# A factorization network on eight cores: feature copies made by one-hot matmuls on the chip in place of transfers through memory

## The chip, the cores and the metric

One Trainium2 chip, all 8 of its cores, in two dies (cores 0 to 3 and 4 to 7). The batch of 2048 samples is split, 256 to a core; all weights and tables are given to every core. The metric is the device time of the slowest core in microseconds.

## The reference, cut to what matters

```python
e = jnp.stack([tbl_f[ids[:, f]] for f in range(39)], axis=1)   # (2048, 39, 32); written out in full there
conv1 = einsum('bid,bjd,ijk->bkd', e, e, W1)                   # W1: (39, 39, 128)
hidden1, final1 = conv1[:, :64], conv1[:, 64:]
conv2 = einsum('bid,bjd,ijk->bkd', e, hidden1, W2)             # W2: (39, 64, 128)
z = sum(concatenate([final1, conv2], axis=1), axis=2)          # over d: (2048, 192)
h = relu(concatenate([z, dense_ctx], axis=1) @ W_top1 + b_top1)
h = relu(h @ W_top2 + b_top2)
y = h @ W_top3
```

The 39 tables have 1,000 to 125,000 rows of 32 numbers. `hidden1` needs, for each sample, all products of two features, element by element in d. `final1` and `conv2` are summed over d, so Gram matrices (feature against feature, feature against hidden row) serve for them.

## The kernel before, in words

**Layout.** A core's 256 samples are 4 groups (q) of 64 places; 64 places are cut into six chunks, `PLACES = [10, 10, 12, 12, 12, 8]`, and for the small tables and the last layers into two tiles of 32 places (128 samples).

**Look-up.** The 32 larger tables are gathered by GpSimd, one indirect DMA per place (L352), into `emb_main`. The 7 tables of 1,000 rows are looked up by one-hot matmuls: VectorE splits the table into three bf16 parts (L665), makes the ones (L657), TensorE's `look_up(tile)` multiplies (L473, 56 bf16 matmuls a tile), and VectorE adds the three parts (`add_parts`, L671). `hot_looked` counts the banks that are done; VectorE waits for it in `add_parts`, ScalarE ahead of clearing the arena (L552).

**Copies of the features.** Products of pairs need feature rows side by side. Each partition row stands for a feature i and one of three rotations (117 rows), and five copies of x, each turned round the ring of 39 features by `ROTATION`, are made through memory: the gathered rows are spilled to the DRAM tensor `xt` (L265 on SyncE or ScalarE, L254 for the small tables), and SyncE fetches each copy back in up to three transfers (L310, 14 a chunk), and once more by group for the transposes (L317). The copies are double-buffered; fetches for chunk c wait for the last product of chunk c-2.

**Products and hidden rows.** VectorE multiplies copy u by copy v (L606, one instruction for each of seven `PRODUCTS` a chunk) into a ring of three blocks. TensorE's `hidden_step` (L372) multiplies each block by the pair weights: 8 float32 matmuls, two halves by four groups q, each 32 columns wide, the four of a half in different column groups of the array. They add up over the seven steps in `hidden[chunk % 2]`.

**Gram matrices.** When a chunk's seven steps are done, VectorE turns the hidden rows (`turn_hidden`, L627), and TensorE multiplies, a place at a time (`gram_group`, L392), the turned rows by a block-diagonal `xdiag` that ScalarE spreads (`spread_x`, L528). A chunk has two groups of places. ScalarE copies each group out of PSUM (`gram_copy`, L506, ten passes a group). Group j of chunk c-1 stands behind hidden step `GRAM_STEPS[j]` (1 and 2) of chunk c; group 1 uses the other chunk's hidden banks.

**The end.** `final_sums` (L410, L413) of the first tile lie between the steps of the last chunk, then come the last two Gram groups, the second tile's sums and the three top layers (L428, L429, L447, L460).

The order on each engine is written out by hand; each engine works through its own list and waits on semaphores. VectorE is two products ahead of TensorE's steps (`AHEAD`).

Of the kernel before, what the change touches and what calls it, by code (L numbers as in the profile page):

```python
# [18 lines left out]
F = 39  # L28
# [3 lines left out]

Q = 4
PLACES = [10, 10, 12, 12, 12, 8]
# [3 lines left out]
SLICE = MOST * D  # L38
COLS = Q * SLICE
TILES = BC // P  # L40
TILE_PLACES = P // Q
SPARE = CHUNKS % 2
ACT_SPILLS = [1, 2, 3]
TILE_OF = [first // TILE_PLACES for first in FIRST[:-1]]
TILE_ENDS = [FIRST.index(TILE_PLACES * (t + 1)) for t in range(TILES)]


# [9 lines left out]
HOT_COLS = TILES * HOT_C * REST * P  # L57
COPY_COLS = max(COLS, HOT_COLS // 2 // 4)
# [4 lines left out]
THIRDS = 3  # L63
ROWS = THIRDS * F
PRODUCTS = [(0, 4), (0, 1), (0, 2), (1, 2), (0, 3), (1, 3), (2, 3)]
STEPS = len(PRODUCTS)
LAST = STEPS - 1
ROTATION = [(0, 0, 0), (1, 2, 5), (4, 10, 12), (15, 19, 18)]
LEFT, = set(range(1, F // 2 + 1)) - {min((ROTATION[v][g] - ROTATION[u][g]) % F, (ROTATION[u][g] - ROTATION[v][g]) % F)
                                     for u, v in PRODUCTS if v < 4 for g in range(THIRDS)}  # L70
ROTATION.append((0, LEFT))
COPIES = len(ROTATION)
COPY_USES = [[t for t, uv in enumerate(PRODUCTS) if u in uv] for u in range(COPIES)]
LOAD_ORDER = sorted(range(COPIES), key=lambda u: COPY_USES[u][0])
AGAIN = -(-max(map(max, ROTATION)) // Q) * Q
XROWS = F + AGAIN
# [39 lines left out]

HIDDEN_BANK = [0, 4]
GRAM_BANK = 2
SUMS_BANK = 6


# [9 lines left out]
def build(nc, main_table, rest_tables, all_ids, rest_ids, pairs, finals, layers, dense, xt, y_out):  # L131
    with ExitStack() as ctx:
# [12 lines left out]
        emb_rest = sb("emb_rest", [P, TILES, REST * D], F32)  # L145
        turned = sb("turned", [P, FIRST[-1], GS + 1], F32)
        copies = sb("copies", [P, 2 * COPIES, COPY_COLS], F32)
        x_copy = [[copies[0:ROWS, COPIES * s + u, :] for s in range(2)] for u in range(COPIES)]
        blocks = sb("blocks", [P, RING, COLS], F32)
# [11 lines left out]
        w_pairs = sb("w_pairs", [P, STEPS, HID], F32)  # L161

        w_mirrored = blocks[:, :, :].rearrange("p a b -> p (a b)")[0:ROWS, 0:STEPS * HID].rearrange("p (t k) -> p t k", t=STEPS)

        hot_ones = copies[0:HOT_P, COPIES:COPIES + 4, :].rearrange("p a b -> p (a b)").bitcast(BF16)[:, 0:HOT_COLS]
        hot_ones = hot_ones.rearrange("p (t c n s) -> p t c n s", t=TILES, c=HOT_C, n=REST)
# [6 lines left out]
        zero = sb("zero", [P, 1], F32)  # L173
        z_conv2 = sb("z_conv2", [P, BC], F32)
        z_rest = sb("z_rest", [FIN1 + DENSE, BC], F32)

        act1, act2 = [copies[:, COPIES * SPARE + u, 0:n // P * BC].rearrange("p (m b) -> p m b", b=BC) for u, n in enumerate((T1, T2))]
        y_row = copies[0:1, COPIES * SPARE + 2, 0:BC]
        fin_half = copies[0:FIN1, COPIES * SPARE + 3, 0:P]

        psum = ctx.enter_context(nc.psum_tensor("psum", [P, 8, 512], F32))
        hidden = [psum[:, HIDDEN_BANK[s]:HIDDEN_BANK[s] + HALVES, :] for s in range(2)]
        gram = psum[:, GRAM_BANK:GRAM_BANK + 2, :]

        hot_rows = [hidden[tile][:, :, 0:5 * SPLITS * D].rearrange("p b (n s d) -> p b n s d", n=5, s=SPLITS) for tile in range(TILES)]
# [9 lines left out]
        ones_ready = sem("ones_ready")  # L195
        hot_split = sem("hot_split")
        hot_looked = sem("hot_looked")
        rest_found = sem("rest_found")
        main_spilled = [sem(f"main_spilled{c}") for c in range(CHUNKS)]
        again_spilled = [sem(f"again_spilled{c}") for c in range(CHUNKS)]  # L200
        rest_spilled = [sem(f"rest_spilled{t}") for t in range(TILES)]
        x_by_group = [sem(f"x_by_group{c}") for c in range(CHUNKS)]
        copied = [[sem(f"copied{u}_{s}") for s in range(2)] for u in range(COPIES)]
# [8 lines left out]
        thirds_cleared = sem("thirds_cleared")  # L212
        xt_ready = sem("xt_ready")
        multiplied = sem("multiplied")
# [21 lines left out]
        def gram_banks(chunk, j):  # L236
            return hidden[chunk % 2] if j == 1 else gram
# [7 lines left out]
        def columns(chunk):  # L245

            first, last = FIRST[chunk] * D, FIRST[chunk + 1] * D
            at = TILE_OF[chunk] * TILE_PLACES * D
            return slice(first, last), slice(first - at, last - at)

        def spill_rest(engine, tile):

            engine.wait_ge(rest_found, len(HOT_BANKS) * (tile + 1))
            engine.dma_start(xt[tile, MAIN:F].rearrange("f q n -> f (q n)").rearrange("f (s d) -> s f d", d=D),  # L254
                             emb_rest[:, tile, :].rearrange("s (f d) -> s f d", d=D)).then_inc(rest_spilled[tile], 16)

        def spills(c):

            return (0, MAIN, main_spilled[c]), (F, AGAIN, again_spilled[c])

        def spill_main(engine, c, first, some, spilled):

            engine.wait_ge(main_gathered[c], 16 * PLACES[c])
            cols, in_tile = columns(c)
            engine.dma_start(xt[TILE_OF[c], first:first + some, :, in_tile].rearrange("f q n -> (f q) n"),  # L265
                             emb_main[0:some * Q, cols]).then_inc(spilled, 16)

        def copy_of(chunk, u):

            return x_copy[u][chunk % 2][:, 0:Q * PLACES[chunk] * D]  # L270
# [22 lines left out]
        def _(sp):  # L293
            def load_copies(c):
                sp.wait_ge(rest_spilled[TILE_OF[c]], 16)
                sp.wait_ge(main_spilled[c], 16)
                if c < 2:
                    sp.wait_ge(thirds_cleared, c + 1)
                for n, v in enumerate(LOAD_ORDER):
                    if c == 1 and n == 0:  # L300

                        sp.wait_ge(hot_looked, TILES * len(HOT_BANKS))
                    if n == 1:

                        sp.wait_ge(again_spilled[c], 16)
                    if c >= 2:

                        sp.wait_ge(multiplied, steps_done(c - 2, COPY_USES[v][-1]))
                    for g, r in enumerate(ROTATION[v]):
                        sp.dma_start(copy_of(c, v)[g::THIRDS, :].rearrange("f (q n) -> f q n", q=Q),  # L310
                                     xt[TILE_OF[c], r:r + F, :, columns(c)[1]]).then_inc(copied[v][c % 2], 16)

            def load_by_group(c):

                cols, in_tile = columns(c)
                for q in range(Q):
                    sp.dma_start(emb_main[MAIN * q:MAIN * (q + 1), cols], xt[TILE_OF[c], 0:MAIN, q, in_tile]  # L317
                                 ).then_inc(x_by_group[c], 16)
# [9 lines left out]
            for c in range(CHUNKS):  # L328
                if c == 0:
                    spill_rest(sp, 0)  # L330
                    for first, some, spilled in spills(c):
                        spill_main(sp, c, first, some, spilled)
# [465 lines left out]
```

## Time and profile before

| | us |
|---|---|
| median of 3 runs | 253.18 |
| lowest, highest | 252.98, 270.71 |
| span of the profiled execution (its slowest core, 5) | 248.4 |
| spans of the cores | 189.1 to 248.4 |
| busy: PE, DVE, ACT, POOL | 117.9, 94.7, 60.8, 62.0 |

PE is TensorE, PEld its weight loads, DVE VectorE, ACT ScalarE, POOL GpSimd, SP SyncE; a trailing q means the queue of the engine that issues DMAs. The page gives the span of the profiled execution and no time of its own beside it; what lies around the span is taken as the 4.8 us from it to the median. Spans run from the first to the last instruction of a core. L352 is line 352 of the kernel printed above. A float32 matmul leaves two records, a bf16 matmul one.

### The profile page before, as it was taken

What the parts mean: (1) busy time and instruction counts of PE and PEld (TensorE: products, weight loads), DVE (VectorE), ACT (ScalarE), POOL (GpSimd) and SP (SyncE); (2) the same over time, 40 slices, a digit from 0 to 9 for tenths busy, and PEclk for the clock granted to TensorE, in tenths of its full rate; (3) what the DMA queues carried; (4) which work ended last, traced back from release to release, by engine and by line L of the source; (5) the groups of instructions that cost most, each with busy time, mean ns of one, the idle gap of its engine ahead of it and who ended that gap; (6) DMA issues with size and microseconds to landing.
All of it is one profiled execution on the core that took longest, in us unless ns stands there. A gap on an engine that the chain in (4) does not pass through costs nothing.

```text
span 248.4 us, 2779 instructions; the slowest of 8 cores (189.1 to 248.4 us)
## 1 busy us (share of the span) xinstructions
PE 117.9 (47%) x1112; PEld 67.7 (27%) x1112; DVE 94.7 (38%) x118; ACT 60.8 (24%) x152; POOL 62.0 (25%) x68
## 2 busy tenths in 40 slices
PE   0006110000000001536879247767975993999796
PEld 0005000000000001411244014312621531787796
DVE  0527000000000016027969222487957955722403
ACT  8100000000000000400309201561680490392601
POOL 4778777777777100000000000000000000000000
PEclk9999655555555555755999956799995897799999
DMA  4696001210000002578997877789289455700000
GB/s 79 146 242 226 13 13 15 13 15 14 13 13 13 5 0 61 157 191 235 233 241 142 162 167 124 117 240 249 91 232 230 128 159 159 238 3 0 3 0 3
DMA packets 22567, 27.22 MB, mean 110 GB/s; under 512 B 4772, under 2 KB 22042, under 8 KB 22298
## 3 DMA queue, kind: packets, MB, share of 16 engines
q1 hardware_dynamic: 18874, 24.97, 40.3%
q0 software_dynamic: 2048, 1.05, 3.8%
q10 hardware_dynamic: 1632, 1.02, 1.3%
q8 instruction: 9, 0.15, 0.3%
q14 instruction: 4, 0.03, 0.1%
HBM read 25.10 MB, written 1.93 MB: 109 GB/s over the span
## 4 chain that ended last, share of the span: by engine, by line
another core or an unknown queue 29%; DMA 25%; SPq 22%; PE 15%; DVE 6%; issue 3%; DVEq 0%
SPq L310 19%; DMA copies<-xt 13%; DMA arena<-in_rest_tables 6%; DMA xt<-emb_main 6%; PE psum L410 4%; PE psum L372 3%; PE psum L392 3%; SPq L317 3%; DVE blocks L606 2%; DVE arena L665 2%; PE psum L447 2%; PE psum L413 1%; PE psum L429 1%; PE psum L428 1%
## 5 line engine op out<-in xcount | busy, mean ns | idle before, releaser
L606 DVE TENSOR_TENSOR blocks<-copies 117x1536 f32<-117x1536 f32 (+2 forms) x42 | 64.9, 1575 | 49.9 <-DMA copies<-xt 44.7
L372 PE MATMUL psum<-blocks,w_pairs 117*32 117x384 f32 (+2 forms) x672 | 66.2, 532 | 35.6 <-DVE blocks L606 35.4
L352 POOL DMA_INDIRECT emb_main<-in_main_table,rows_main x64 | 61.8, 965 | 19.6 <-issue 17.0
L473 PE MATMUL psum<-arena,copies 125*128 125x96 bf16 x112 | 10.8, 264 | 91.7 <-DVE copies L657 56.3
L506 ACT ACTIVATE arena<-psum 32x240 f32<-32x240 f32 (+5 forms) x116 | 36.1, 311 | 54.8 <-PE psum L392 53.5
L372 PEld LDWEIGHTS psum<-blocks,w_pairs 117*32 117x32 f32 x672 | 20.9, 122 | 73.6 <-issue 40.2
L473 PEld LDWEIGHTS psum<-arena,copies 125*128 125x128 bf16 x112 | 8.7, 133 | 93.7 <-DVE copies L657 57.8
L671 DVE TENSOR_REDUCE emb_rest<-psum 128x160 f32<-128x480 f32 (+1 forms) x4 | 1.9, 502 | 71.1 <-remote 71.1
L552 ACT ACTIVATE arena<-zero 128x3328 f32<-128x3328 f32 x1 | 3.0, 2976 | 95.6 <-PE psum L473 95.6
L392 PE MATMUL psum<-xdiag,turned 128*103 128x156 f32 x128 | 21.3, 319 | 0.0
L392 PEld LDWEIGHTS psum<-xdiag,turned 128*103 128x103 f32 x128 | 18.5, 182 | 7.8 <-issue 6.7
L528 ACT ACTIVATE xdiag<-turned 32x468 f32<-32x468 f32 (+2 forms) x24 | 13.3, 554 | 19.1 <-DVE turned L593 16.5
L410 PE MATMUL psum<-arena,weights 128*128 128x128 f32 x80 | 9.9, 278 | 1.3 <-issue 1.3
L410 PEld LDWEIGHTS psum<-arena,weights 128*128 128x128 f32 x80 | 9.3, 192 | 2.3 <-issue 2.3
L627 DVE STREAM_TRANSPOSE turned<-psum 128x384 f32<-128x384 f32 (+2 forms) x12 | 5.8, 518 | 4.9 <-PE psum L372 4.9
L657 DVE TENSOR_SCALAR copies<-arena,row_number 125x640 bf16<-125x640 int16 (+2 forms) x24 | 7.3, 381 | 0.0
L665 DVE TENSOR_TENSOR arena<-arena 125x1280 f32<-125x1280 f32 (+1 forms) x4 | 4.4, 1090 | 6.4 <-DMA arena<-in_rest_tables 6.4
L620 DVE TENSOR_SCALAR copies<-psum,weights 128x128 f32<-128x128 f32 x9 | 2.8, 347 | 4.2 <-PE psum L447 2.5
L447 PE MATMUL psum<-copies,weights 128*128 128x128 f32 x32 | 4.0, 278 | 0.0
L447 PEld LDWEIGHTS psum<-copies,weights 128*128 128x128 f32 x32 | 3.7, 192 | 0.2 <-issue 0.2
L634 DVE TENSOR_TENSOR z_rest<-psum,copies 64x128 f32<-64x128 f32 x2 | 0.6, 283 | 8.1 <-ACT z_conv L536 8.1
L547 ACT ACTIVATE copies<-zero 117x1792 f32<-117x1792 f32 x2 | 3.3, 1688 | 0.0
(28 smaller groups left out, 33.5 us busy)
## 6 DMA issues: line engine op xcount, KB each, us to landing
copies<-xt SPq DMA_DIRECT2D x42, 234.0 KB
copies<-xt SPq DMA_DIRECT2D x28, 195.0 KB
copies<-xt SPq DMA_DIRECT2D x14, 156.0 KB
weights<-in_finals SPq DMA_DIRECT2D x1, 1728.0 KB
weights<-in_layers SPq DMA_DIRECT2D x1, 1028.0 KB, 5.0
emb_main<-in_main_table,rows_main POOLq DMA_INDIRECT x64
arena<-in_rest_ids SPq DMA_DIRECT2D x2, 448.0 KB, 5.9
arena<-in_rest_tables SPq DMA_DIRECT2D x1, 875.0 KB
```

Of the source, the lines that this page charges most:

```text
L310: sp.dma_start(copy_of(c, v)[g::THIRDS, :].rearrange("f (q n) -> f q n", q=Q), xt[TILE_OF[c], r:r + F, :, columns(c)[1]]).then_inc(copied[ ...
L317: sp.dma_start(emb_main[MAIN * q:MAIN * (q + 1), cols], xt[TILE_OF[c], 0:MAIN, q, in_tile]).then_inc(x_by_group[c], 16)
L352: pool.indirect_dma_start(out=emb_main[:, at * D:(at + 1) * D], out_offset=None, in_=main_table, in_offset=bass.IndirectOffsetOnAxis(ap=ro ...
L372: mm = nc.tensor.matmul(hidden[chunk % 2][32 * q:32 * q + 32, half, 0:width], w_pairs[0:ROWS, t, half * HALF_HID:(half + 1) * HALF_HID], b ...
L392: mm = nc.tensor.matmul(gram_banks(chunk, j)[0:GS, bank, at:at + GM], turned[:, FIRST[chunk] + place, 0:GS], xdiag[:, place, :], start=Tru ...
L410: nc.tensor.matmul(fin_conv2[:, cols], w_fin2[:, n, :], gram2[:, n, cols], start=(n == 0), stop=(n == FH - 1))
L447: mm = nc.tensor.matmul(out[m], wt2[:, c, m * P:(m + 1) * P], act1[:, c, tile_columns(tile)], start=(c == 0), stop=(c == T1 // P - 1))
L473: mm = nc.tensor.matmul(hot_rows[tile][:, bank, n - tables.start], hot_ones[:, tile, c, n, :], hot_upper[:, :, n, c, :], start=(c == 0), s ...
L506: return nc.scalar.activation(out[:, :, cols].rearrange("p h (u b) -> p h u b", u=2), g[rows, features], ACT.Copy)
L528: op = nc.scalar.activation(xdiag[rows, places, q * F:(q + 1) * F], turned[rows, FIRST[chunk] + places.start:FIRST[chunk] + places.stop, H ...
L606: nc.vector.tensor_tensor(blocks[0:ROWS, (n - 1) % RING, 0:Q * PLACES[chunk] * D], copy_of(chunk, u), copy_of(chunk, v), ALU.mult).then_in ...
L665: nc.vector.tensor_tensor(hot_parts[:, s + 1, tables], hot_parts[:, s, tables], hot_upper[:, s, tables], ALU.subtract).then_inc(hot_split, 1)
```

## The change

The DRAM tensor, the spills, the fetches and the reloads go, and the copies are made by TensorE and ScalarE:

- **Pairs.** The 741 pairs of features are covered by 127 quadruples in place of rotations; a partition row is a quadruple, copy u holds its u-th feature. Four copies instead of five, seven products as before: (0,0), (0,1), (0,2), (1,2), (0,3), (1,3), (2,3). The first step's matmuls use 64 rows for each half; the others all 128.
- **Layout.** The gathered rows stand by group (partition 32 q + feature), so that the transpose for `xdiag` needs no reload.
- **Selections.** For each chunk VectorE makes what is left of the float32 rows after their upper half (`left_main`), and of that again (`last_main`): three bf16 parts. TensorE adds them up with a one-hot matrix `select`, 32 rows (one group q) at a time, into four PSUM banks, 16 bf16 matmuls a copy; ScalarE copies the four banks to SBUF in one pass. The small tables' parts come from the look-up's PSUM by transposes (`turn_rest`).
- **Order.** Chunks of 12, 12, 8, 12, 12, 8 places. `hidden` has one pair of banks instead of two. Gram groups stand behind steps 1 and 3, selections behind steps 2, 3, 4, 5 (chunk 0: 5, 5, 6, 6), `prepare` of the next chunk behind step 1 (chunk 0: 4).
- **Ring.** Copies lie in six slots; a copy's slot comes free with the last product that reads the copy six before.

The core of the diff:

```diff
-PLACES = [10, 10, 12, 12, 12, 8]
+PLACES = [12, 12, 8, 12, 12, 8]
-GRAM_STEPS = [1, 2, 4]
+SELECT_AFTER = [[5, 5, 6, 6]] + [[2, 3, 4, 5]] * (CHUNKS - 1)
+PREPARE_AT = [4] + [1] * (CHUNKS - 1)
+GRAM_STEPS = [1, 3, 6]
-HIDDEN_BANK = [0, 4]
+HIDDEN_BANK = 0
 GRAM_BANK = 2
+SELECT_BANK = 4
@@ TensorE
+            def select_copy(chunk, u):
+                n = COPIES * chunk + u
+                cols = columns(chunk)
+                width = PLACES[chunk] * D
+                if n == 0:
+                    pe.wait_ge(select_ready, 1)
+                if n:
+                    pe.wait_ge(copied, n)
+                if u == 0:
+                    pe.wait_ge(main_ready, chunk + 1)
...
+                for part, moving in enumerate((upper, middle, last_main[:, cols], rest)):
+                    if u == 0 and part == SPLITS:
+                        pe.wait_ge(rest_ready, TILE_OF[chunk] + 1)
+                    for q in range(Q):
+                        rows = slice(32 * q, 32 * q + 32)
+                        mm = nc.tensor.matmul(selected[:, q, 0:width], select[rows, part // SPLITS, u, :], moving[rows, :],
+                                              start=(part == 0), stop=(part == SPLITS))
+                mm.then_inc(copy_selected, 1)
@@ ScalarE
+            def copy_out(chunk, u):
+                n = COPIES * chunk + u
+                act.wait_ge(copy_selected, n + 1)
...
+                if n >= SLOTS:
+                    old, v = divmod(n - SLOTS, COPIES)
+                    act.wait_ge(multiplied, steps_done(old, COPY_USES[v][-1]))
+                nc.scalar.activation(copy_of(chunk, u).rearrange("p (q n) -> p q n", q=Q),
+                                     selected[:, :, 0:PLACES[chunk] * D], ACT.Copy).then_inc(copied, 1)
             for chunk in range(CHUNKS):
+                for t in range(STEPS):
+                    if chunk and t in GRAM_STEPS[0:len(GROUPS[chunk - 1])]:
+                        j = GRAM_STEPS.index(t)
+                        gram_copy(chunk - 1, j)
+                        if j == 1:
+                            spread_x(chunk, 0)
...
+                    if chunk < CHUNKS - 1:
+                        for u in range(COPIES):
+                            if SELECT_AFTER[chunk][u] == t:
+                                copy_out(chunk + 1, u)
@@ VectorE
+            def prepare(chunk):
+                cols = columns(chunk)
+                dve.wait_ge(main_gathered[chunk], 16 * PLACES[chunk])
+                nc.vector.tensor_tensor(left_main[:, cols], emb_main[:, cols], halves_of(emb_main[:, cols]), ALU.subtract).then_inc(main_left, 1)
+                nc.vector.transpose(turned[:, FIRST[chunk]:FIRST[chunk + 1], HID:HID + MAIN],
+                                    emb_main[:, cols].rearrange("p (r d) -> p r d", d=D)).then_inc(xt_ready, 1)
+                dve.wait_ge(main_left, chunk + 1)
+                nc.vector.tensor_tensor(last_main[:, cols], left_main[:, cols], halves_of(left_main[:, cols]), ALU.subtract).then_inc(main_ready, 1)
...
             cast_indices(1)
-            add_parts(0)
             ones(1, slice(0, REST), range(HOT_C))
+            dve.wait_ge(rest_cleared, 1)
+            turn_rest(0)
+            prepare(0)
```

## Rows read from the trace of the kernel before

**Rows 1.** Spans and granted clock of the cores and dies
```profile
core 5: 248.4 us, clock 0.766
...
die 0 (median of its cores): 197.4 us, clock 0.825
die 1 (median of its cores): 239.9 us, clock 0.772
```
**Rows 2.** Timeline of core 0, 19 to 33 us, TensorE: start, duration, group
```profile
19.49 4.66 PE L473 MATMUL psum<-arena,copies 125*128 125x96 bf16 x56 [19.49 <-DVE arena L665]
27.51 4.66 PE L473 MATMUL psum<-arena,copies 125*128 125x96 bf16 x56 [3.35 <-DVE copies L657]
```
**Rows 3.** Timeline of core 5, 0 to 100 us
```profile
19.91 3.94 PE L473 MATMUL psum<-arena,copies 125*128 125x96 bf16 x44 [19.91 <-issue]
...
41.87 0.24 PE L473 MATMUL psum<-arena,copies 125*128 125x96 bf16 x1 [2.67 <-issue]
...
87.07 0.66 DVE L671 TENSOR_REDUCE emb_rest<-psum 128x160 f32<-128x480 f32 x1 [63.79 <-remote]
95.06 0.36 DVE L671 TENSOR_REDUCE emb_rest<-psum 128x64 f32<-128x192 f32 x1 [7.33 <-remote]
```
**Rows 4.** Timeline of core 4, 84 to 95 us, TensorE
```profile
84.20 0.24 PE L473 MATMUL psum<-arena,copies 125*128 125x96 bf16 x1 [2.56 <-issue]
87.00 0.24 PE L473 MATMUL psum<-arena,copies 125*128 125x96 bf16 x1 [2.56 <-issue]
...
92.60 2.88 PE L372 MATMUL psum<-blocks,w_pairs 117*32 117x320 f32 x7 [0.46 <-issue]
```
**Rows 5.** Stages of core 5: busy us (records) of each engine, PEclk, DMA share, GB/s
```profile
22.70:95.00 72.30, 3.84 (x24) 1.83 (x21) 1.24 (x3) 0.00 (x0) 46.15 (x49) 0.53 0.11 14
...
107.60:208.00 100.40, 70.85 (x648) 29.56 (x648) 64.03 (x53) 36.99 (x100) 0.00 (x0) 0.84 0.75 181
...
230.80:248.40 17.60, 14.40 (x136) 13.37 (x134) 4.55 (x14) 4.45 (x17) 0.00 (x0) 1.00 0.01 2
```
**Rows 6.** Timeline of core 5, VectorE, first products of first and last chunk
```profile
107.65 1.49 DVE L606 TENSOR_TENSOR blocks<-copies 117x1280 f32<-117x1280 f32 x1 [8.80 <-DMA copies<-xt]
...
207.61 1.23 DVE L606 TENSOR_TENSOR blocks<-copies 117x1024 f32<-117x1024 f32 x1 [5.05 <-DMA copies<-xt]
```
**Rows 7.** The page's costliest groups: busy us, mean ns | idle before, releaser
```profile
L606 DVE TENSOR_TENSOR blocks<-copies 117x1536 f32<-117x1536 f32 (+2 forms) x42 | 64.9, 1575 | 49.9 <-DMA copies<-xt 44.7
```
**Rows 8.** Groups of instructions of core 5 by form, same columns
```profile
L372 PE MATMUL psum<-blocks,w_pairs 117*32 117x384 f32 x336 | 36.7, 573 | 19.6 <-DVE blocks L606 19.6
L606 DVE TENSOR_TENSOR blocks<-copies 117x1536 f32<-117x1536 f32 x21 | 36.2, 1754 | 25.4 <-DMA copies<-xt 24.7 <-PE psum L372 0.6
...
L506 ACT ACTIVATE arena<-psum 64x480 f32<-64x480 f32 x8 | 4.5, 565 | 50.0 <-PE psum L392 49.9
...
L587 DVE STREAM_TRANSPOSE turned<-emb_main 128x384 f32<-128x384 f32 x3 | 1.7, 573 | 0.0
...
L671 DVE TENSOR_REDUCE emb_rest<-psum 128x160 f32<-128x480 f32 x2 | 1.3, 654 | 63.8 <-remote 63.8
...
L506 ACT ACTIVATE arena<-psum 64x304 f32<-64x304 f32 x2 | 0.8, 416 | 0.0
```
**Rows 9.** Timeline of core 0, 126 to 156 us: one chunk's pieces
```profile
136.20 1.04 DVE L627 STREAM_TRANSPOSE turned<-psum 128x384 f32<-128x384 f32 x2
...
142.05 1.50 PE L372 MATMUL psum<-blocks,w_pairs 117*32 117x384 f32 x16
142.16 6.90 ACT L506 ACTIVATE arena<-psum 64x480 f32<-64x480 f32 x20 [13.91 <-PE psum L392]
...
143.48 1.84 PE L392 MATMUL psum<-xdiag,turned 128*103 128x156 f32 x12
...
149.08 2.43 ACT L528 ACTIVATE xdiag<-turned 32x468 f32<-32x468 f32 x4
```
**Rows 10.** Timeline of core 5, 207 to 249 us: Gram groups of the end
```profile
212.55 2.78 PE L392 MATMUL psum<-xdiag,turned 128*103 128x156 f32 x12
...
228.37 2.37 PE L392 MATMUL psum<-xdiag,turned 128*103 128x156 f32 x16
```

More of the change, by code:

```diff
@@ new lines, in led_by_all, with place @@
+def led_by_all(quads, half):
+    leader = {}
+    def place(want, seen):
+        for n, quad in enumerate(quads):
+            if want[0] in quad and n not in seen:
+                seen.add(n)
+                if n not in leader or place(leader[n], seen):
+                    leader[n] = want
+                    return True
+        return False
+    for side in range(2):
+        for f in range(F):
+            place((f, side), set())
+    rows = [[], []]
+    for n, quad in enumerate(quads):
+        if n in leader:
+            f, side = leader[n]
+            rows[side].append((f,) + tuple(x for x in quad if x != f))
+    for n, quad in enumerate(quads):
+        if n not in leader:
+            rows[len(rows[0]) >= half].append(quad)
+    return rows[0] + rows[1]
@@ L66 @@
+HALF_ROWS = P // 2
+ROW_FEATURES = led_by_all(quadruples(), HALF_ROWS)
+COPIES = 4
+PRODUCTS = [(0, 0), (0, 1), (0, 2), (1, 2), (0, 3), (1, 3), (2, 3)]
 STEPS = len(PRODUCTS)
 LAST = STEPS - 1
[L68 to L72, printed above, removed]
@@ L236, in gram_banks @@
         def gram_banks(chunk, j):
-            return hidden[chunk % 2] if j == 1 else gram
+            return hidden if chunk == CHUNKS - 1 and j == 1 else gram
         def gram_places(chunk, j):
@@ L245, in columns @@
         def columns(chunk):
[L247 to L266, printed above, removed]
+            return slice(FIRST[chunk] * D, FIRST[chunk + 1] * D)
         def copy_of(chunk, u):
-            return x_copy[u][chunk % 2][:, 0:Q * PLACES[chunk] * D]
+            return copies[:, slot_of(chunk, u), 0:Q * PLACES[chunk] * D]
         def tile_columns(tile):
@@ L293, in _ @@
         def _(sp):
[L294 to L318, printed above, removed]
             sp.dma_start(ids[:, :], all_ids).then_inc(ids_loaded, 16)
@@ L554, in spill @@
-            def spill(c):
-                for first, some, spilled in spills(c):
-                    spill_main(act, c, first, some, spilled)
-            spill(ACT_SPILLS[0])
-            spill_rest(act, 1)
+            act.wait_ge(select_loaded, 16)
+            nc.scalar.activation(select[:, :, :, :].rearrange("p a u m -> p (a u m)"), select_words, ACT.Copy).then_inc(select_ready, 1)
+            for u in range(COPIES):
+                copy_out(0, u)
+            for tile in range(TILES):
+                act.wait_ge(hot_looked[tile], len(HOT_BANKS))
@@ L706, in _ @@
                         multiply(of, step)
+                    if chunk < CHUNKS - 1 and t == PREPARE_AT[chunk]:
+                        prepare(chunk + 1)
             turn_hidden(CHUNKS - 1)
```

283 lines of the change are left out of this document (163 added, 120 removed).

## The prediction

> **What bounds the kernel now.** I read the spans of the cores first. Die 0 ends after a median of 197.4 us, die 1 after 239.9, and the slowest, core 5, after 248.4 at a mean granted clock of 0.766 [rows 1]. The kernel gives every core the same work, so the question is where die 1 loses some 45 us.
>
> The timelines answer it. On core 0 the look-ups of the small tables (L473) are two clean runs of 56 matmuls, 4.66 us each [rows 2]. On core 5 the first 44 pass at that pace; of the other 12 the last issues at 41.87 us, and VectorE, which waits for the 40th, sums its first bank at 87.07 and the second at 95.06 [rows 3]. On core 4, which got through the first look-up undisturbed, the second one crawls at one matmul per 2.8 us, and the first rows at a normal pace come after 92 us [rows 4]. So from about 23 to 95 us TensorE on all four cores of die 1 does next to nothing: 24 matmuls in 72.3 us on core 5, with DMA at 11% [rows 5]. Nothing the program waits for explains it: weights and tables are in, GpSimd's gathers run on. What holds TensorE, no row shows; that it lets go of cores 4 and 5 within 3 us of one another does show. I call it the hold. The page's 248.4 us lie 4.8 us under the median of the runs, 253.18. I take these 4.8 us as what lies around the span, so the hold is in the timed runs as well.
>
> After the hold the copies bound the kernel. On core 5 the first product starts at 107.65 us and the first of the last chunk at 207.61 [rows 6]; over the whole span VectorE's products wait 44.7 us for the copies that SyncE fetches back from memory, against 64.9 us of products [rows 7], while the 16 DMA engines are 75% busy in this stage [rows 5]. The last Gram group ends at 230.74 (228.37 + 2.37 [rows 10]), and 17.7 us of top layers follow, at a full clock [rows 5].
>
> **The change, part by part.** *Removed:* the spills (L254, L265), the 84 copy transfers (L310), the reloads by group (L317), and with them the 44.7 us of waiting [rows 7]. SyncE's queue keeps loads only, and they are long done.
>
> *The hold.* Nothing of the change comes ahead of 23 us: the ids, the gathers, the table split and the first look-up are as before, so I leave the hold as it is and core 5's second bank at 95.1. VectorE then turns the looked-up rows: two transposes out of PSUM, one of 1024 columns, one sum. At 0.57 us for 384 columns and about 1.07 ns for each more, and with the sum near the 0.65 us row [rows 8], that is 3.2 us. The two subtractions and the transpose of `prepare` are 0.55 + 0.57 + 0.55 = 1.7 us by the same slope, so `main_ready` comes at 100.0. The second look-up's 4.66 us (the casting of its ones is ahead of the wait now) lie beside that. A first selection and copy, 3.0 us (below), put the first product at 103.2: 4.5 us earlier than now.
>
> *One copy.* Each of the 24 copies is 16 bf16 matmuls of 32 rows over 384 (or 256) columns, and one ScalarE pass of 1536 (1024) columns out of four banks. ScalarE reads 480 PSUM columns in 565 ns and 304 in 416 [rows 8]: 0.85 ns a column and 158 ns fixed, so 1.46 us (1.03). For the selection, 384 columns at 2.4 GHz are 160 ns. If the four row groups run side by side, as the four column groups of L372 do (a step of 8 float32 matmuls, 16 records of 573 ns, takes 1.50 us [rows 8, 9]), it is 0.64 us; one after another 2.56. The weight loads bound it too: 128 bf16 columns and a 96-column matmul go at 83 ns a pair [rows 2], 16 of them 1.3 us. I take 1.3 us, as those are the only bf16 matmuls shown, and keep 0.7 and 2.6. With the handoffs a copy alone is 3.0 us.
>
> The Trainium skill (TensorE: Matmul & The Clock Gate, Part 3) measured four row tiles of 512 columns at 3.07 times the serial pace; by that, an estimate, a selection is 2.56 / 3.07 = 0.83 us and the sum below comes 6 us lower. The traces here hold no row-tiled matmul. Against the change speaks its TensorEngine Tiling (Array Packing), Key Properties: a change of the tiling mode drains the array. Here L372's column tiles and the full-width L392 follow one another with no gap that shows (142.05 + 1.50 against a start at 143.48 [rows 9]), so eight more changes a chunk are counted at nothing.
>
> *The chain of one chunk.* ScalarE has one order: Gram copy, copy 0, Gram copy, spread, copies 1, 2, 3. PSUM holds one selected copy and one Gram group at a time, so TensorE's next selection waits for `copied`, and behind it on TensorE stand the products' steps. From one filled first Gram group to the next, with 12 places on both sides: Gram copy 3.45 (6.90 for two), second Gram group 1.84 and a handoff of 0.1, with copy 0 beside it; Gram copy 3.45; spread 2.43; copy 1, 1.46; selection 2, 1.4 with handoff; copy 2, 1.46; selection 3, 1.4; step 6, 1.5; turning the hidden rows 1.04 and a handoff; steps 0 and 1, 2.8; Gram group 1.9 [rows 9]. That is 24.3 us, of which ScalarE works 15. Where a neighbour has 8 places, narrower copies, steps, spreads or Gram groups take 1.7 us off; that is so in each of the four cycles: 4 x 22.6 = 90.4 us. VectorE's work, 7 x 1.75 [rows 8] plus about 2.8 for 12 places, is 15 us and is hidden, and so are its two new subtractions.
>
> *Start and end.* Chunk 0 has four copies one after another (9.0 us to the last), the second tile's turning on VectorE (3.2), four products (7.0), and `prepare` only behind them (1.7): the first selection of chunk 1 starts 20 us after the first product. Its four copies with step 6 between, steps 0 and 1 and the Gram group end 35 us after the first product. The end, from the fourth chunk's first Gram group to the last group, is as now: 215.33 to 230.74, 15.4 us [rows 10]. The top layers stay 17.7.
>
> *Clock.* Those durations are at the high level. The mean granted clock after the hold was 0.84 [rows 5], some 30% of the time at 1.2 GHz, and TensorE's pieces on this chain are about 60 us. The new chain leaves it idle in stretches of 4 to 5 us a chunk as well. At 0.84 they would be 11 us longer; I add 7.
>
> Sum: 103.2 + 35 + 90.4 + 15.4 + 7 + 17.7 = 268.7 us of span, and 4.8 around it: 273.5. The stage from first product to last Gram group, 123.1 us now, becomes 148: the transfers were slow but ran beside everything, and their place is taken by a chain through ScalarE that nothing runs beside.
>
> **Rivals.**
> - *The hold goes (205 us).* Die 1 behaves like die 0. For it: one program, and die 0 shows nothing of it [rows 1, 2]. Against: it stands in the median, and it begins in work that is not changed. Then the ones are ready at 26, `prepare` at 31, the first product at 34: 34 + 148 + 17.7 + 4.8 = 205.
> - *The hold stays, and the copies hide (236 us).* If ScalarE's and TensorE's pieces overlap so that VectorE sets the pace, the stage is its own work, 64.9 us of products [rows 7] and some 21 of turns and subtractions, with 25 for the waits of chunk 0 and the last steps: 103.2 + 111 + 17.7 + 4.8 = 236. For it: all three engines have about 15 us of work a chunk. Against: the order of ScalarE above.
> - *The hold grows (300 us or more).* The new program hands TensorE the second look-up at once and selections behind it, all inside the hold. If what holds it lets records through rather than counts time, 56 more matmuls at core 4's 2.8 us or core 5's pace come before the first copy: 30 us and more on top. For it: the crawl's even pace. Against: the common end on cores 4 and 5, which had got to different work.
> - *The row tiles run one after another.* 1.3 us more for each selection on the chain, 11 in all with the start: 288 us. A part of the forecast's own range.
>
> **How the numbers follow.** The forecast, hold as it is and a chain through ScalarE: 0.48, own range 255 (selections 0.7, clock full, ScalarE's passes 10% cheaper) to 290, of which 0.06 lies within 2%. The hold goes: 0.27, all faster. Copies hide: 0.10, 0.08 faster and 0.02 the same. The hold grows: 0.15, slower. Faster 0.35, same 0.08, slower 0.57; 2% is about what a measurement of this kernel can tell from no change. The range must take in the case without a hold, so it is wide: 198 to 293 leaves out the lower end of that case and most of the last.
>
> **What would show it.** In the new profile: L473's crawl on die 1 between 23 and 95 us and a first product near 103; ScalarE's copy passes near 1.46 us; selections between 0.7 and 2.6 us for 16 matmuls; first products of neighbouring chunks 22 to 25 us apart; waits of TensorE for ScalarE of 4 to 5 us before selection 2. The forecast is wrong if all eight cores end near 200 us, if chunks follow at 18 us or less, or if the first product comes after 110 us.

## The result, and the profile after

| | before | after |
|---|---|---|
| median of 4 runs, us | 253.92 | 261.75 |
| lowest to highest, us | 252.98 to 270.71 | 260.29 to 263.67 |
| profiled execution, us | | 261.3, span 259.5 |

The changed kernel is slower: ratio 1.032, 95% interval 1.022 to 1.042. The kernel before's run of 270.71 us fell in a slower state in which some executions on this chip run, and the ratio is taken from runs outside it. The forecast was slower too, but by 8.0% (273.5), more than double what came. The 12.2 us between forecast and profiled run are taken apart below.

The spans of the cores, beside [rows 1]:

```profile
core 0: 189.3 us, clock 0.901
...
core 5: 258.4 us, clock 0.941
...
core 7: 259.5 us, clock 0.947
die 0 (median of its cores): 191.9 us, clock 0.893
die 1 (median of its cores): 257.4 us, clock 0.944
```

The two dies went opposite ways. Die 0 is 5.5 us faster than before (197.4), die 1 17.5 us slower (239.9). So the change is not simply worse; something makes it worse on the die that ends last.

The page's busy line, chain and costliest groups; the first group answers to [rows 7]:

```profile
PE 136.7 (53%) x1496; PEld 72.7 (28%) x1496; DVE 105.1 (40%) x133; ACT 89.9 (35%) x175; POOL 62.6 (24%) x68
...
DMA packets 4130, 6.96 MB, mean 27 GB/s; under 512 B 1302, under 2 KB 3474, under 8 KB 3858
...
PE 35%; another core or an unknown queue 26%; ACT 16%; DVE 12%; DMA 6%; issue 4%; SPq 0%; DVEq 0%
...
L669 DVE TENSOR_TENSOR blocks<-copies 128x1536 f32<-128x1536 f32 (+1 forms) x42 | 65.0, 1572 | 50.3 <-PE psum L392 40.9
L544 ACT ACTIVATE copies<-psum 128x1536 f32<-128x1536 f32 (+1 forms) x24 | 31.4, 1309 | 108.0 <-PE psum L366 107.8
```

The products cost what they did (65.0 us for 42). They no longer wait 44.7 us for copies out of memory, but now wait 40.9 us for TensorE's steps: the wait was exchanged, not removed. The 26% of "another core or an unknown queue" is what the prediction calls the hold, the stretch from about 23 to 95 us in which TensorE of one die gets almost nothing through: the page finds no releaser in the program for it.

Timeline of core 7, TensorE and VectorE, beside [rows 3, 4]:

```profile
21.37 3.54 PE L499 MATMUL psum<-arena,copies 125*128 125x96 bf16 x42 [21.37 <-issue]
...
77.77 0.24 PE L499 MATMUL psum<-arena,copies 125*128 125x96 bf16 x1 [2.70 <-issue]
80.68 0.24 PE L499 MATMUL psum<-arena,copies 125*128 125x96 bf16 x1 [2.67 <-issue]
...
95.97 3.44 PE L499 MATMUL psum<-arena,copies 125*128 125x96 bf16 x41 [0.49 <-issue]
```

```profile
95.33 1.31 DVE L652 STREAM_TRANSPOSE rest_split<-psum 128x480 f32<-128x480 f32 x2 [67.56 <-remote]
...
103.29 1.76 DVE L669 TENSOR_TENSOR blocks<-copies 128x1536 f32<-128x1536 f32 x1 [2.70 <-ACT copies L544]
```

42 matmuls pass, then they come singly, most of the time one every 2.9 us, then the rest at a normal pace from 95 us. The hold is unchanged, and the first product starts at 103.29 us (forecast 103.2).

One chunk's chain on core 7, all engines, beside [rows 9]:

```profile
144.78 2.42 ACT L575 ACTIVATE xdiag<-turned 32x468 f32<-32x468 f32 x4
147.23 1.02 ACT L544 ACTIVATE copies<-psum 128x1024 f32<-128x1024 f32 x1
...
148.31 0.40 PE L366 MATMUL psum<-emb_main,select 32*128 32x256 bf16 x4 [5.04 <-ACT copies L544]
...
149.28 2.79 PE L392 MATMUL psum<-blocks,w_pairs 128*32 128x384 f32 x16
149.40 1.02 ACT L544 ACTIVATE copies<-psum 128x1024 f32<-128x1024 f32 x1 [1.15 <-PE psum L366]
...
152.61 1.50 PE L392 MATMUL psum<-blocks,w_pairs 128*32 128x384 f32 x16
```

TensorE stands 5.04 us for ScalarE's spread and copy pass before selection 2, and comes out of that wait slow: a step takes 2.79 us at 149.28 and 1.50 at 152.61. VectorE's next product then starts at 152.21, after 7.57 us. From the first product to the last Gram group (239.44 + 2.37 = 241.81) the stage is 138.5 us.

### The profile page after: what moved, and what is told of

Its sections match the earlier page's. It is cut to its first block, busy times and chain, and to the rows that moved or that the text cites. A ratio compares the mean times of both kernels' runs of the same rounds, so it can differ in the third digit from the quotient of the medians.

```text
span 259.5 us, 3482 instructions; the slowest of 8 cores (189.3 to 259.5 us)
## 1 busy us (share of the span) xinstructions
PE 136.7 (53%) x1496; PEld 72.7 (28%) x1496; DVE 105.1 (40%) x133; ACT 89.9 (35%) x175; POOL 62.6 (24%) x68
## 4 chain that ended last, share of the span: by engine, by line
PE 35%; another core or an unknown queue 26%; ACT 16%; DVE 12%; DMA 6%; issue 4%; SPq 0%; DVEq 0%
PE psum L392 12%; ACT arena L552 8%; PE psum L416 7%; PE psum L366 6%; DMA arena<-in_rest_tables 6%; ACT copies L544 5%; PE psum L435 4%; DVE blocks L669 4%; ACT xdiag L575 3%; DVE copies L721 2%; DVE arena L729 2%; PE psum L385 2%; PE psum L472 1%; DVE turned L690 1%
## 5 line engine op out<-in xcount | busy, mean ns | idle before, releaser
L669 DVE TENSOR_TENSOR blocks<-copies 128x1536 f32<-128x1536 f32 (+1 forms) x42 | 65.0, 1572 | 50.3 <-PE psum L392 40.9
L544 ACT ACTIVATE copies<-psum 128x1536 f32<-128x1536 f32 (+1 forms) x24 | 31.4, 1309 | 108.0 <-PE psum L366 107.8
L392 PE MATMUL psum<-blocks,w_pairs 128*32 128x384 f32 (+1 forms) x576 | 55.7, 513 | 0.3 <-DVE blocks L669 0.3
L366 PE MATMUL psum<-emb_main,select 32*128 32x384 bf16 (+1 forms) x96 | 9.5, 386 | 30.1 <-ACT copies L544 27.7
L392 PEld LDWEIGHTS psum<-blocks,w_pairs 128*32 128x32 f32 x576 | 16.3, 119 | 29.3 <-issue 24.4
L575 ACT ACTIVATE xdiag<-turned 32x468 f32<-32x468 f32 (+1 forms) x24 | 13.3, 554 | 0.4
L366 PE MATMUL psum<-rest_rows,select 32*128 32x384 bf16 (+1 forms) x96 | 9.6, 389 | 0.0
L690 DVE STREAM_TRANSPOSE turned<-psum 128x384 f32<-128x384 f32 (+1 forms) x12 | 6.3, 534 | 8.0 <-PE psum L392 7.8
L366 PE MATMUL psum<-left_main,select 32*128 32x384 bf16 (+1 forms) x96 | 9.4, 382 | 0.0
L366 PE MATMUL psum<-last_main,select 32*128 32x384 bf16 (+1 forms) x96 | 9.3, 377 | 0.0
```

Of the source, the lines that this page charges most:

```text
L366: mm = nc.tensor.matmul(selected[:, q, 0:width], select[rows, part // SPLITS, u, :], moving[rows, :], start=(part == 0), stop=(part == SPL ...
L392: mm = nc.tensor.matmul(hidden[32 * q:32 * q + 32, half, 0:width], w_pairs[:, t, half * HALF_HID:(half + 1) * HALF_HID], block_of[:, q * w ...
L544: nc.scalar.activation(copy_of(chunk, u).rearrange("p (q n) -> p q n", q=Q), selected[:, :, 0:PLACES[chunk] * D], ACT.Copy).then_inc(copie ...
L575: op = nc.scalar.activation(xdiag[rows, places, q * F:(q + 1) * F], turned[rows, FIRST[chunk] + places.start:FIRST[chunk] + places.stop, H ...
L669: nc.vector.tensor_tensor(blocks[:, (n - 1) % RING, 0:Q * PLACES[chunk] * D], copy_of(chunk, u), copy_of(chunk, v), ALU.mult).then_inc(mul ...
L690: nc.vector.transpose(turned[:, FIRST[chunk]:FIRST[chunk + 1], half * HALF_HID:(half + 1) * HALF_HID], hidden[:, half, 0:PLACES[chunk] * D ...
```

## The experiments

For e1 to e4 the theories were these. *Gathers:* gathers under way hold TensorE on one die. *Time:* the hold ends on its own near 95 us. *Burst:* the bf16 matmuls of the look-up set it off, and it lasts 70 us from there. After e4 the first was sharpened to the *pile:* gathers come faster than something on the held die can take them, and TensorE stands until what has piled up is gone. The other question is the sign: what the hold does to the kernel before, as against the chain alone. The runs were made on three chips; medians are set only against kernels of the same chip.

**e1, twelve gathers.** Only chunk 0 is gathered; the rows of the other chunks come in five plain transfers, so their features are not the ones asked for.

```diff
-            for c in range(CHUNKS):
+            for c in range(1):
                 for at in range(FIRST[c], FIRST[c + 1]):
                     pool.indirect_dma_start(
```

> The changed kernel with GpSimd's gathers for chunk 0 alone (12 of 64); the rows of the other 52 places come by five plain transfers of consecutive table rows, so they are the wrong features. Gathers hold TensorE on die 1: the last of 12 gathers is issued near 18 us, so no matmul crawls, die 1 ends like die 0, near 190 us. A hold counted in time from the start: L499 crawls on die 1 until 92 to 95 us all the same, and the slowest core ends near 259 us. A hold set off by the burst of bf16 matmuls of the look-up: it begins at 23 us all the same and lasts 70 us, 259 us.

Measured 194.47 us. Its spans:

```profile
die 0 (median of its cores): 189.8 us, clock 0.897
die 1 (median of its cores): 191.1 us, clock 0.889
```

The hold is gone with the gathers, so neither the time that has passed nor the burst makes it, as both are here as before. All eight cores end between 186.9 and 192.6 us.

**e2, TensorE after all gathers.** The wait stands ahead of the first look-up.

```diff
+            pe.wait_ge(main_gathered[CHUNKS - 1], 16 * PLACES[CHUNKS - 1])
             look_up(0)
             look_up(1)
```

> The changed kernel, TensorE waiting for all 64 gathers before its first look-up (near 82 to 88 us on die 1, later on die 0). Gathers hold TensorE: no crawl is left on die 1; the first product comes near 100 us there and the span near 250 to 258 us on both dies. Hold counted in time from the start: the first look-up, begun at 83 to 88 us, crawls until 95 us. Hold set off by the bf16 burst: it comes now, from 86 us on for 70 us, and the slowest core ends beyond 310 us.

Measured 262.45 us. TensorE's first rows, core 0 and then core 5:

```profile
85.88 7.55 PE L499 MATMUL psum<-arena,copies 125*128 125x96 bf16 x112 [85.88 <-DMA emb_main<-in_main_table,rows_main]
```

```profile
84.33 3.46 PE L499 MATMUL psum<-arena,copies 125*128 125x96 bf16 x41 [84.33 <-DMA emb_main<-in_main_table,rows_main]
89.59 0.24 PE L499 MATMUL psum<-arena,copies 125*128 125x96 bf16 x1 [1.80 <-issue]
...
95.42 4.63 PE L499 MATMUL psum<-arena,copies 125*128 125x96 bf16 x65 [0.50 <-issue]
```

On core 0 all 112 matmuls run clean. On core 5, where GpSimd had issued its last gather at 81.97 us, 41 pass and the rest still wait until 95.4. That is not what the gather theory expected (no crawl, 250 to 258 us); it is the crawl until 95 us of the time theory, which e1 and e4 rule out. What holds TensorE outlives the issue of the gathers by 13 us, and it does not need TensorE to have waited in it from 21 us on.

It outlives the gathers' landing too. TensorE's wait here is for all 64 of them, and it ended at 84.33 us on core 5, 2.4 us after the last issue; on core 0 it was the same 2.3 us (83.55 to 85.88). In the changed kernel itself, core 7, the DMA engines are done with the gathers by 85 us (the last two figures are the DMA share and GB/s), 11 us before TensorE is let go:

```profile
60.00:80.00 20.00, 1.67 (x7) 0.73 (x7) 0.00 (x0) 0.00 (x0) 15.68 (x17) 1.00 0.11 14
80.00:85.00 5.00, 0.47 (x2) 0.10 (x1) 0.00 (x0) 0.00 (x0) 1.98 (x3) 1.00 0.07 10
85.00:96.00 11.00, 1.72 (x8) 0.85 (x9) 0.67 (x1) 0.00 (x0) 0.00 (x0) 1.00 0.00 0
```

So it is not gathers waiting to be carried out that pile up; if there is a pile, it is of something that each of them leaves behind. What that is, no run shows.

**e3, the kernel before with ten gathers.** The same edit as e1 in the kernel before, with the same features wrong.

> The kernel before with gathers for chunk 0 alone (10 of 64), the other rows by plain transfers of consecutive table rows, so the wrong features. Gathers hold TensorE: die 1 ends like die 0 did, 190 to 200 us, or a little below, as the gathers' packets are gone. The other two theories: 248 us as before.

Measured 205.92 us, spans 195.2 to 204.0, both dies alike (medians 201.2 and 202.2). Expected were 190 to 200 us. Beside e1 on the same chip, the kernel before is now the slower one by 11.5 us. Its products wait 67.7 us for the copies from memory, more than the 44.7 of [rows 7].

**e4, 24 more gathers,** into a tile that nothing reads.

```diff
+            for at in range(24):
+                pool.indirect_dma_start(
+                    out=again[:, at * D:(at + 1) * D], out_offset=None, in_=main_table,
+                    in_offset=bass.IndirectOffsetOnAxis(ap=rows_main[:, at:at + 1], axis=0),
+                ).then_inc(gathered_again, 16)
```

> The changed kernel with 24 more gathers behind the 64, into a tile that nothing reads. Gathers hold TensorE: the hold lasts as long as they do, 24 x 1.21 = 29 us more, so L499 crawls until 121 to 125 us on die 1 and the slowest core ends near 288 us. A hold counted in time or set off by the burst: release at 95 us and a span near 259 us, as before.

Measured 297.19 us (295.85 to 298.74). TensorE on core 5:

```profile
108.42 0.24 PE L507 MATMUL psum<-arena,copies 125*128 125x96 bf16 x1 [2.67 <-issue]
...
130.96 2.48 PE L507 MATMUL psum<-arena,copies 125*128 125x96 bf16 x29 [0.49 <-issue]
```

The release moves from 96 to 131 us, 35 us for 24 gathers, 1.45 us each; die 0 stays at 187 to 191. Expected was a hold as long as the issue of the gathers, to 121 or 125 us. The end of the hold goes by the number of gathers: 3 (the first one's start) + 64 x 1.45 = 96, and 3 + 88 x 1.45 = 131. GpSimd issues most of them 1.21 us apart, so whatever takes 1.45 us for each has 64 x 0.24 = 15 us of work left, by this estimate, when the issue ends at 82.

**e5 and e6, paced gathers.** A memset of a tile that nothing reads, and a wait for it, ahead of every gather: 384 columns in e5, 1152 in e6.

```diff
+                    nc.gpsimd.memset(idle[:, :], 0.0).then_inc(idled, 1)
+                    pool.wait_ge(idled, at + 1)
                     pool.indirect_dma_start(
```

> The changed kernel with a GpSimd memset of 384 columns ahead of each gather, so that gathers are issued every 1.6 to 1.9 us instead of 1.21. Theory: on die 1 something serves gathers at 1.44 us each (24 more moved the release by 35 us, from 95 to 130.5) and TensorE's records wait in turn behind them; issued every 1.21 us they pile up, issued every 1.6 us or more they don't, so the crawl goes or shrinks to a few us and the slowest core ends between 190 and 205 us. Rival, gathers under way hold TensorE on die 1 whatever their pace: the hold lasts longer with them, to 105 to 125 us, and the slowest core ends at 270 to 285 us.

> The same with a memset of 1152 columns, a gather every 2.2 us or more. Pile-up theory: no hold, but the last chunks may wait for their rows: 190 to 215 us. Rival: hold to 145 us or more, span over 300 us.

e5 measured 196.77 us, with all cores between 187.6 and 194.9. GpSimd and TensorE on core 4:

```profile
3.60 1.09 POOL L342 DMA_INDIRECT emb_main<-in_main_table,rows_main  x1 [0.28 <-POOL idle L340]
4.69 0.43 POOL L340 MEMSET idle<- 128x384 f32 x1
5.39 0.95 POOL L342 DMA_INDIRECT emb_main<-in_main_table,rows_main  x1 [0.27 <-POOL idle L340]
6.34 0.43 POOL L340 MEMSET idle<- 128x384 f32 x1
7.04 1.03 POOL L342 DMA_INDIRECT emb_main<-in_main_table,rows_main  x1 [0.27 <-POOL idle L340]
```

```profile
19.46 4.81 PE L503 MATMUL psum<-arena,copies 125*128 125x96 bf16 x56 [19.46 <-DVE arena L733]
27.70 4.66 PE L503 MATMUL psum<-arena,copies 125*128 125x96 bf16 x56 [3.44 <-DVE copies L725]
```

All 64 gathers are there, one every 1.65 us or somewhat more, and both look-ups run clean: no hold on any core. e6, at one per 2.30 us, took 227.19 us, beyond the 190 to 215 expected: no hold either (all cores 222.0 to 225.3), but the last gathers come at 158 to 161 us and the last chunks wait for them. So the number of gathers alone does not hold TensorE; their pace decides.

**e7, gathers tied to products.** The gathers of chunks 2 to 5 each wait for a product two chunks before; the first 24 are still issued at full pace.

```diff
                 for at in range(FIRST[c], FIRST[c + 1]):
+                    if c >= 2:
+                        pool.wait_ge(multiplied, steps_done(c - 2, (at - FIRST[c]) * STEPS // PLACES[c]))
                     pool.indirect_dma_start(
```

> The changed kernel, the gathers of chunks 2 to 5 each behind a product of two chunks before (24 gathers at the start, then about one in 1.7 us). Pile-up theory: the first 24 are served by 3 + 24 x 1.44 = 38 us, so the crawl on die 1 ends there, the first product comes near 45 us, and the slowest core ends near 200 us. Rival, any gather under way holds TensorE: TensorE crawls during each of the 40 later ones too and the slowest core stays at 255 us or more.

Measured 206.57 us (206.33 to 209.81). TensorE on core 1:

```profile
20.24 3.54 PE L501 MATMUL psum<-arena,copies 125*128 125x96 bf16 x42 [20.24 <-DVE arena L731]
...
36.94 0.24 PE L501 MATMUL psum<-arena,copies 125*128 125x96 bf16 x1 [1.94 <-issue]
37.67 5.14 PE L501 MATMUL psum<-arena,copies 125*128 125x96 bf16 x62 [0.49 <-issue]
```

Released at 37.67: 3 + 24 x 1.45 = 37.8, a figure that e4 had given before this run. The held die is die 0 here (197.8 to 204.5; die 1 187.1 to 190.9). That goes with the chip: on the chip of the first four experiments it was die 1 in every run that had a hold, on those of all later ones die 0.

**e8, half of the Gram copies on VectorE.** A test of the chain: ScalarE's passes into the hidden half of the arena go to VectorE, which copies them behind products 2 and 4.

```diff
-                if chunk < CHUNKS - 1:
-                    copy(gram2[0:HID], slice(0, F, 2), slice(0, HID))
-                    copy(gram2[HID:P, 0:FH - 1], slice(1, F, 2), slice(0, HID))
...
+                    if chunk and t in (2, 4):
+                        copy_gram2(chunk - 1, t // 2 - 1)
```

> The changed kernel with the hidden half of every Gram group (two of ScalarE's ten passes, 1.1 us) copied by VectorE instead. If the chain through ScalarE sets the pace between the hold and the end, as the sum had it, each of the four cycles loses up to 2.2 us: 5 to 9 us less, 253 to 257 us, ratio 1.00 to 1.01 to the kernel before. If VectorE or TensorE sets the pace: no change, 261 us, or more.

Measured 255.53 us (254.0 to 256.56) against 248.81 of the kernel before on that chip: inside the expected time, but not level with the kernel before. The changed kernel was not run on that chip without pacing or ties, so the medians do not price the edit. Its stage from the first product to the last Gram group does, as that was 135 to 141 us on every core of the changed kernel, e1, e4, e5 and e11: in e8 it takes 133.1 us on core 1 and 131 to 134 on all eight. On the die without a hold the spans are 182.0 to 185.6, against 187.1 to 190.9 in e7 on the same chip.

**e9 to e12, what pacing gives.** e11 is e5 again, timed; e9 is e8 and e5 together; e10 is the kernel before with e5's pacing; e12 is e11 with a memset of 48 columns.

> The changed kernel with both: a memset of 384 columns ahead of each gather, and VectorE copying the hidden half of the Gram groups. Paced gathers take the hold away (about 60 us) and the shorter chain through ScalarE 5 to 9 us more: 187 to 192 us, ratio 0.74 to 0.76 to the kernel before. If the two don't add up: 195 us or more.

> The kernel before with the same memset ahead of each gather. Pile-up theory: no hold either, and the transfers through memory set the pace, as in the run with 10 gathers (205.9 us): 200 to 210 us. So without a hold the change is worth 4 to 6%. If the change had won only by its gathers' timing: 195 us.

> The changed kernel with the memset of 384 columns ahead of each gather, once more and timed beside the others: 195 to 198 us as in its single run. Against the kernel before with the same memset it shows what the change is worth without the hold; against the version with VectorE's Gram copies what those are worth.

> The changed kernel with a memset of 48 columns ahead of each gather: about one gather in 1.3 to 1.4 us. If the gathers of the held die are served at 1.44 us each and TensorE is held until the pile is gone, a pace just below that keeps a small pile all the way: the crawl lasts until 88 to 95 us and the slowest core ends near 255 us. If any slower pace helps in proportion, the release comes at 60 to 80 us. If the real threshold lies lower than 1.4 us: no hold, 197 us.

| one chip | median, us | lowest to highest |
|---|---|---|
| kernel before | 253.58 | 249.33 to 271.81 |
| e10, before, paced | 216.50 | 216.05 to 216.89 |
| e11, changed, paced | 195.85 | 194.54 to 197.53 |
| e9, changed, paced, VectorE's Gram copies | 193.98 | 193.78 to 194.73 |
| e12, changed, 48 columns | 216.16 | 214.65 to 216.26 |

With the hold gone the change wins by 20.6 us (195.85 against 216.50, a tenth), and either kernel gains more from one memset per gather than the change could cost or give. e9 is the fastest kernel, 60 us under the median of the one before and 55 under its lowest run. e10 came out 6.5 us over its expected range: its products wait 63.3 us for their copies from memory. Part of the 20.6 us may be what pacing costs the kernel before, as its stage is longer in e10 than in e3 (157.3 against 144.1 us on the slowest core); with few gathers on both sides, in e1 and e3, the change won by 11.5.

e9 gained 1.9 us on e11, less than e8's stage led one to hope for, and lies above the 187 to 192 expected. Part of that shows on core 1:

```profile
91.83 0.56 DVE L638 TENSOR_TENSOR left_main<-emb_main 128x384 f32<-128x384 f32 x1 [2.29 <-DMA emb_main<-in_main_table,rows_main]
```

The faster chain reaches a chunk before its paced gathers have come. A pace between e12's and e5's was not tried.

e12 was expected at 255 if any pile brought the whole hold back, and came at 216. Core 3, ScalarE and TensorE:

```profile
37.99 1.45 ACT L548 ACTIVATE copies<-psum 128x1536 f32<-128x1536 f32 x1 [16.82 <-remote]
```

```profile
32.24 0.35 PE L370 MATMUL psum<-rest_rows,select 32*128 32x384 bf16 x4
39.50 0.51 PE L370 MATMUL psum<-emb_main,select 32*128 32x384 bf16 x4 [6.91 <-ACT copies L548]
```

Its gathers start at 3.31 and the last at 102.98 us, one per 1.58 us on average, but one per 1.37 in the stretches without a disturbance: at times faster than the one per 1.45 us of e4, at times slower. TensorE finishes the first selection at 32.59, ScalarE hears of it at 37.99; ScalarE finishes at 39.44 and TensorE goes on at 39.50. So the hold comes in pieces, and what is late in this pair is the handoff that leaves TensorE, not the one that reaches it. The run also answers a doubt about e5: the memset and the wait for it are here as well, and the hold comes back with the faster pace. By such pieces die 0 came to 200.9 to 212.8 us, against 188.8 to 192.1 on die 1.

**A rival that no run settles: the recording.** Every execution timed here, those of the medians too, has the spans and clocks of its cores on record, so its instructions were being recorded while it ran. On the held die records are missing, and mostly those of DMA landings: the trace of the changed kernel has 1171 of them for core 0 and 245 for core 7, which do the same work; in e5, without a hold, the cores of the die that is held on that chip have 912 to 956 and the others 1152 to 1171. So records are lost on the die that is held, and far more of them when it is. Whether the gathers hold TensorE by way of the recording, and whether there is a hold when nothing is recorded, stays open.

## Why the prediction was right or wrong

The direction and the hold were right, and the path in the main. What failed was the size of the loss, in the terms that price the chain and what lies around it: 7 us for the clock, 1.3 us for a selection, 35 us for the start and 4.8 us around the span. They turned a loss of 3% into one of 8%.

**The hold.** Forecast: unchanged, second bank at 95.1, first product at 103.2, at 0.48 against 0.27 that it goes and 0.15 that it grows. It stayed: 95.33 and 103.29. The argument that it stands in the median and begins in unchanged work was sound. "Nothing the program waits for explains it" was a miss in reading: GpSimd's gathers stood in the same stretch (46.15 us busy in [rows 5]), and e1, e4, e5 and e7 show that the hold comes and goes with their number and pace, though not by what path. The forecast needed only that they were untouched, but with the cause known there would have been a price per gather, and the cheap repair. The fear that records are let through by count fell too: the second look-up's 56 matmuls inside the hold cost nothing, since the release is a time set by the gathers (e4, e7).

**The chain.** The mechanism was right in the main: products wait for steps, steps for selections, selections for ScalarE, with the wait of about 5 us before selection 2 (5.04; 4.68 to 5.14 in the four cycles). One thing in the path was off: behind selection 2 the forecast put copy pass 2, where TensorE's step behind it, 2.79 us at the low clock, ended later and set the start of selection 3 (152.00). Four cycles, from the start of one chunk's first Gram group to that of the last, took 224.24 - 134.09 = 90.2 us (forecast 90.4), the end 15.7 (15.4), the top layers 17.7 (17.7). The start was 32.6 where 35 was forecast, the copy passes 1.45 and 1.02 us (1.46 and 1.03).

**The selections and the clock: two terms off that met in part.** A selection of 12 places at 2.4 GHz took 0.86 us, not the 1.3 I took from weight loads in pairs:

```profile
122.47 0.35 PE L366 MATMUL psum<-emb_main,select 32*128 32x384 bf16 x4 [1.66 <-DVE last_main L643]
122.64 0.35 PE L366 MATMUL psum<-left_main,select 32*128 32x384 bf16 x4
122.81 0.34 PE L366 MATMUL psum<-last_main,select 32*128 32x384 bf16 x4
122.98 0.35 PE L366 MATMUL psum<-rest_rows,select 32*128 32x384 bf16 x4
```

Four groups of four start 0.17 us apart: the row tiles do run side by side. The Trainium skill (TensorE: Matmul & The Clock Gate, Part 3), cited in the prediction for 3.07 times the serial pace and so 0.83 us, agrees with these 0.86, and would have been the better value. At 1.2 GHz, as at 100.19 behind the hold, the same 16 take 1.47 us. The allowance of 7 us for the clock was not needed on top: the stage's granted clock was 0.90, not 0.84, and what the low level cost (the 2.79 us step) was paid back by the selections. Counted with 1.3 us they had held spare: eight lie on the chain of the four cycles, four of 12 places and four of 8 (0.86 and 0.63 us at 2.4 GHz), which makes 4 x 0.44 + 4 x 0.67 = 4.4 us. As the cycles came out at their forecast, the low level took back about 4 us in them. This is an estimate from these rows; no run takes the two apart.

**The rest of the 12.2 us** between 273.5 and 261.3: 7 the clock allowance, 3.0 what lies around the span (I took the 4.8 us from the span to the median; it is 1.8 or 1.9 in each of the four runs after, so the profiled run of before was shorter than the median one), 2.4 the start. The remaining terms come to 0.2 the other way. Two small sums of the prediction are loose, and neither bears on the miss: 95.1 + 3.2 + 1.7 + 3.0 is 103.0 and not 103.2, and eleven selections at 0.83 instead of 1.3 us make 5 us less and not 6.

**Why it is slower, where the forecast said only "a chain nothing runs beside".** The stage from the first product to the last Gram group, by core:

| stage, us | held core | core without a hold |
|---|---|---|
| before | 230.74 - 107.65 = 123.1 (core 5) | 176.94 - 39.17 = 137.8 (core 0) |
| after | 241.81 - 103.29 = 138.5 (core 7) | 171.68 - 33.40 = 138.3 (core 0) |

The new chain takes 135 to 141 us on held and free cores alike, and in e1, e4, e5 and e11. The old stage depends on who else fetches copies: on core 0 the 16 DMA engines are 91% busy from 40 to 100 us, on core 5, which runs much of its stage after die 0 and the gathers are done, 75%, for the same flow (178 and 181 GB/s). The hold had put the two dies one after the other and so made the old kernel's transfers on the last die cheap. With all eight cores in step, the old stage takes 186.36 - 42.29 = 144.1 us in e3 and 157.3 in e10 (core 6), the new one 140.5 in e1 and 140.9 in e11, each on the core where it is longest. So the change loses 15.4 us of stage and gains 4.4 at its start on the held die, and gains on the other. That the transfers slow one another is shown by the stages and the shares; by which path they do was not tried.

**The rivals.** "The hold goes" was priced at 205; made to happen it gave 194.47 to 196.77, since the 7 and 3.0 us above were in that price too. "Copies hide" fell: VectorE waits 50.3 us. "The hold grows" fell for this change and came true in e4 by another edit. "Row tiles in series" fell.

## What to carry to other kernels

Before pricing a change, ask whether the cores that end last are in a state that the change does not touch: here a 70 us stall common to both kernels decided the sign, and without it the verdict turned round (205.9 against 194.5 with few gathers, 216.5 against 195.9 with paced ones). A stall that no wait of the program explains should be followed to the engines that are busy all through it, and tested by taking their work away (e1), adding to it (e4) and spreading it out (e5). A string of indirect gathers issued as fast as GpSimd can may go with a stall of another engine far longer than the gathers take; a small pause between them cost little here, as long as the last gathers still came ahead of their chunk. And where a stall has no releaser, compare what the traces of a held and a free core contain, not only when their instructions run: records that are missing on one of them make the recording itself a suspect.

## What the hardware showed that I had not expected

- With gathers issued one per 1.21 us on all eight cores, TensorE of one die was released at 3 us plus 1.45 us for each of them (37.7, 96 and 131 us for 24, 64 and 88), though the 64 had landed by 84.3 us (e2). At one per 1.65 us there was no trace of the hold.
- On the cores shown 41 or 42 matmuls passed before TensorE stood, at 20 us as well as at 84 (e2); on core 6 of the changed kernel it was 56 and 16 more. In the long holds most then came one per 2.91 us, twice 1.45.
- The held die was the same in all runs of one chip, die 1 on one of the experiments' chips and on that of the timing, die 0 on two others. Why one die and never both, over what path gathers reach TensorE's handoffs, and whether that path is the recording, stays open.
- A selection on row tiles followed a step on column tiles with no gap that shows (and a step a selection: 159.69 + 0.34 against a start at 159.96 on core 7), so counting the changes of tiling mode at nothing did no harm here. The ends of matmuls are modelled, so a cost of some 0.1 us at a change could hide in them.
